# A chain of small VectorE and TensorE operations signals from its last update instead of from separate semaphore instructions

## The edit

A step's or pivot's last update carries the increment that the next product waits for; VectorE's wait for that update and its two increments go. The bank of the chain is opened once at the first link and released once after the last; the links between count on the semaphores `step_row` and `pivot_row`. Series terms, squares, the sums kept and divided in attention, low parts and expert sums are waited for by the bank's own read count, where before VectorE (ScalarE for the kept sums) waited for its own operation and then raised a second semaphore.

```diff
--- before.py
+++ after.py
...
             def denominators(l, g):
 
                 bank = open_bank(pe, (l, "D", g), SIDE_BANK)
-                pe.wait_ge(*on("sums_kept", (l, g)))
+                wait_read(pe, l, "A", g)
                 for t in range(NQ[l] // P):
                     done = mmul(bank[:, t * G:(t + 1) * G], oT[g][:, t * P:(t + 1) * P], pick, start=True, stop=True)
                 done.then_inc(*bank_filled((l, "D", g)))
...
 
             def schur_row(j):
 
-                bank = open_bank(pe, ("HH", j), HH_BANK)
+                bank = ps[:, HH_BANK, :]
                 if j == 0:
+                    open_bank(pe, ("HH",), HH_BANK)
                     pe.wait_ge(*on("first_constants_loaded"))
                     pe.wait_ge(*on("schur_constants_loaded"))
-                pe.wait_ge(*on("schur_reduced", j - 1))
+                    wait_read(pe, "gram", 0)
+                else:
+                    pe.wait_ge(*on("schur_reduced", j - 1))
                 mmul(bank[0:D, 0:D + 1], eye[0:D, j:j + 1].to_broadcast([D, D]), schur[:, j:j + D + 1], start=True,
-                     stop=True).then_inc(*bank_filled(("HH", j)))
+                     stop=True).then_inc(*(bank_filled(("HH",)) if j == D - 2 else sig("step_row", j)))
 
             def fixing_product(i):
 
...
 
             def pivot_row(j):
 
-                bank = open_bank(pe, ("LU", j), HH_BANK)
+                bank = ps[:, HH_BANK, :]
+                if j == 0:
+                    open_bank(pe, ("LU",), HH_BANK)
                 pe.wait_ge(*on("rows_reduced", j - 1))
-                mmul(bank[0:D, j:D], eye[0:D, j:j + 1].to_broadcast([D, D]), W[:, j:D], start=True, stop=True).then_inc(*bank_filled(("LU", j)))
+                mmul(bank[0:D, j:D], eye[0:D, j:j + 1].to_broadcast([D, D]), W[:, j:D], start=True, stop=True).then_inc(*(bank_filled(("LU",)) if j == D - 1 else sig("pivot_row", j)))
 
             def rotation_turned(k):
                 if k == 0:
...
 
             def series_product(i):
                 bank = open_bank(pe, ("series", i), SIDE_BANK)
-                pe.wait_ge(*on("series_term", i - 1))
+                if i:
+                    wait_read(pe, "series", i - 1)
+                else:
+                    pe.wait_ge(*on("norm_step", NORM_PARTS - 1))
                 for k in range(2):
                     done = mmul(bank[0:D, k * D:(k + 1) * D], xs[:, 1 - k, :], ex[:, k, :], start=True, stop=True)
                 done.then_inc(*bank_filled(("series", i)))
 
             def square_product(i):
                 bank = open_bank(pe, ("square", i), SIDE_BANK)
-                pe.wait_ge(*(on("squared", i - 1) if i else on("series_term", TAYLOR - 1)))
+                wait_read(pe, *(("square", i - 1) if i else ("series", TAYLOR - 1)))
                 for k in range(2):
                     done = mmul(bank[0:D, k * D:(k + 1) * D], ex[:, 1 - k, :], ex[:, k, :], start=True, stop=True)
                 done.then_inc(*bank_filled(("square", i)))
...
                 sp.dma_start(b2[:, l - 1, :], dram[LAYERS[l] + "_b2"][0].partition_broadcast(P)).then_inc(*dma("b2_loaded", l))
 
             def store_low(l, i):
-                sp.wait_ge(*on("low_part", (l, i)))
+                wait_read(sp, l, "QK", i)
                 for dst, src in stored(i, 1, part_l[i]):
                     sp.dma_start(dst, src).then_inc(*dma(f"low_part_stored_{i}", (l, i)))
 
...
             def keep_sums(l, g):
                 bank = filled(act, l, "A", g)
                 run(oT[g][:, 0:NQ[l]], bank[:, 0:NQ[l]], ACT.Copy).then_inc(*read(l, "A", g))
-                wait_read(act, l, "A", g)
-                act.sem_inc(*sig("sums_kept", (l, g)))
 
             def exponent(l, beat):
                 bank = filled(act, l, "S", beat)
...
                 v.scalar_tensor_tensor(out=part_l[i][0:rows, :], in0=bank[0:rows, :], scalar=qk_col[0:rows, l, i:i + 1],
                                        in1=part_h[i][0:rows, :].bitcast(F32), op0=ALU.mult if l == 1 else ALU.add,
                                        op1=ALU.subtract).then_inc(*read(l, "QK", i))
-                wait_read(dve, l, "QK", i)
-                dve.sem_inc(*sig("low_part", (l, i)))
 
             def keep_values(l, t):
                 bank = filled(dve, l, "V", t)
...
             def gram_kept(i):
                 bank = filled(dve, "gram", 0)
                 v.tensor_copy(schur[:, 0:D], bank[0:D, 0:D]).then_inc(*read("gram", 0))
-                wait_read(dve, "gram", 0)
-                dve.sem_inc(*sig("schur_reduced", -1))
 
             def step(j):
 
-                bank = filled(dve, "HH", j)
+                bank = ps[:, HH_BANK, :]
+                if j == D - 2:
+                    filled(dve, "HH")
+                else:
+                    dve.wait_ge(*on("step_row", j))
                 if j == 0:
                     dve.wait_ge(*on("schur_constants_loaded"))
                 weights, window = bank[0:D, 2 * D:3 * D], schur[:, j + 1:j + 1 + D]
                 lin_step(v.reciprocal(hh[:, 0:1], bank[0:D, 0:1]))
                 lin_step(v.scalar_tensor_tensor(out=weights, in0=hh[:, 0:1].to_broadcast([D, D]), scalar=limit[:, j:j + 1],
                                                 in1=bank[0:D, 1:D + 1], op0=ALU.max if j % 2 else ALU.min, op1=ALU.mult))
-                lin_step(v.scalar_tensor_tensor(out=window, in0=weights, scalar=schur[:, j:j + 1], in1=window, op0=ALU.mult, op1=ALU.subtract))
-                dve.sem_inc(*sig("schur_reduced", j))
-                dve.sem_inc(*read("HH", j))
+                v.scalar_tensor_tensor(out=window, in0=weights, scalar=schur[:, j:j + 1], in1=window, op0=ALU.mult,
+                                       op1=ALU.subtract).then_inc(*sig("schur_reduced", j))
+                if j == D - 2:
+                    dve.wait_ge(*on("schur_reduced", j))
+                    dve.sem_inc(*read("HH"))
 
             def fixing(i):
                 bank = filled(dve, "gram", 1) if i == 2 else filled(dve, "fix", i)
...
 
             def pivot(j):
 
-                bank = filled(dve, "LU", j)
+                bank = ps[:, HH_BANK, :]
+                if j == D - 1:
+                    filled(dve, "LU")
+                else:
+                    dve.wait_ge(*on("pivot_row", j))
                 y, p, later = bank[0:D, j:j + 1], pivots[:, j:j + 1], slice(j + 1, D)
                 lin_step(v.tensor_scalar(p, y, -0.5, y, ALU.is_ge, ALU.add))
                 if j < D - 1:
                     over = bank[0:D, D + j + 1:2 * D]
                     lin_step(v.reciprocal(hh[:, 1:2], p))
                     lin_step(v.tensor_scalar(over, bank[0:D, later], hh[:, 1:2], -1.0, ALU.mult, ALU.mult))
-                    lin_step(v.scalar_tensor_tensor(out=W[:, later], in0=over, scalar=W[:, j:j + 1],
-                                                    in1=W[:, later], op0=ALU.mult, op1=ALU.add))
-                dve.sem_inc(*sig("rows_reduced", j))
-                dve.sem_inc(*read("LU", j))
+                    v.scalar_tensor_tensor(out=W[:, later], in0=over, scalar=W[:, j:j + 1],
+                                           in1=W[:, later], op0=ALU.mult, op1=ALU.add).then_inc(*sig("rows_reduced", j))
+                else:
+                    dve.sem_inc(*read("LU"))
 
             def turn(k):
                 if k == 0:
...
                     lin_step(v.tensor_scalar(xs[:, 1, :], bank[0:D, 0:D], hs[0:D, 15:16], -1.0, ALU.mult, ALU.mult))
                     lin_step(v.scalar_tensor_tensor(out=ex[:, :, :], in0=bank[0:D, 0:D].unsqueeze(1).to_broadcast([D, 2, D]), scalar=0.0,
                                                     in1=e64.unsqueeze(1).to_broadcast([D, 2, D]), op0=ALU.mult, op1=ALU.add))
-                    dve.sem_inc(*sig("series_term", -1))
                 dve.sem_inc(*read("norm", part))
                 dve.sem_inc(*sig("norm_step", part))
 
...
                 pair = bank[0:D, 0:2 * D].rearrange("p (i n) -> p i n", i=2)
                 v.scalar_tensor_tensor(out=ex[:, :, :], in0=pair, scalar=over_k[:, i:i + 1],
                                        in1=e64.unsqueeze(1).to_broadcast([D, 2, D]), op0=ALU.mult, op1=ALU.add).then_inc(*read("series", i))
-                wait_read(dve, "series", i)
-                dve.sem_inc(*sig("series_term", i))
 
             def squaring(i):
                 bank = filled(dve, "square", i)
...
                 lin_step(v.tensor_tensor(more, pair, ex[:, :, :], ALU.subtract))
                 v.scalar_tensor_tensor(out=ex[:, :, :], in0=more, scalar=flags[:, i:i + 1], in1=ex[:, :, :],
                                        op0=ALU.mult, op1=ALU.add).then_inc(*read("square", i))
-                wait_read(dve, "square", i)
-                dve.sem_inc(*sig("squared", i))
 
             def center(c):
 
...
```

(16 more changed lines are left out.)

## The program it belongs to

```python
def _L1_cond_ref(x, cond, P, W, b):          # P is 288 x 64
    U, _ = jnp.linalg.qr(P)
    R = _rotation(cond, W, b)                # expm of a skew 64 x 64 matrix
    z = jnp.einsum('btn,nd->btd', x, U)
    z_rot = jnp.einsum('btd,bde->bte', z, R)
    return x + jnp.einsum('btd,nd->btn', z_rot - z, U)

def _attention(h, W_qkv, b_qkv, W_proj, b_proj):   # 16 heads of 18
    scores = jnp.einsum('blhd,bmhd->bhlm', q * scale, k)
    attn = jax.nn.softmax(scores, axis=-1)
    o = jnp.einsum('bhlm,bmhd->blhd', attn, v).reshape(b, l, c)
    return o @ W_proj + b_proj
```

## Baseline

| what | value |
|---|---|
| time, median of 3 (lowest to highest) | 691.19 us (690.34 to 693.2) |
| the profiled execution, its own time | 689.79 us |
| its span in the profile (core 1, the slowest) | 688.0 us |
| TensorE, VectorE, ScalarE, GpSimd busy | 575.9, 394.2, 271.3, 181.5 us |
| 37 to 52 us (first QR steps): TensorE busy, VectorE busy, granted clock | 9.36, 11.11 of 15 us, 0.54 |
| 87 to 196 us (attention of the first layer) | 99.03, 60.69 of 109 us, 0.90 |
| 216 to 386 us (experts, pivots, exponential) | 160.20, 111.95 of 170 us, 0.98 |

### One profiled run, no edit

How to read it: one execution, slowest core, us unless ns; L and a number is a source line. 1 busy time by engine, 2 the same in 40 slices (tenths; PEclk the granted TensorE clock), 3 DMA queues, 4 the chain that set the end, 5 groups by cost and what they waited for, 6 DMA issues and landing times.

```text
span 688.0 us, 9379 instructions; the slowest of 8 cores (672.4 to 688.0 us)
## 1 busy us (share of the span) xinstructions
PE 575.9 (84%) x3208; PEld 392.8 (57%) x3208; DVE 394.2 (57%) x1091; ACT 271.3 (39%) x431; POOL 181.5 (26%) x175
## 2 busy tenths in 40 slices
PE   4768489889998999899998895378999998667887
PEld 2445243445665677687776774254444687454467
DVE  5578556664435555767658647569661534557431
ACT  6401134333425434606326222204686370415733
POOL 2400033200013352634616314001331161203513
PEclk9968869998999999999999999579999999969999
DMA  7670851100312020331702300456220430452100
GB/s 186 163 199 7 163 121 43 48 24 23 110 33 88 0 79 1 98 118 35 217 1 72 95 12 8 125 169 133 71 62 19 124 95 12 127 149 62 44 1 19
DMA packets 28749, 54.28 MB, mean 79 GB/s; under 512 B 3578, under 2 KB 15262, under 8 KB 28702
## 3 DMA queue, kind: packets, MB, share of 16 engines
q1 hardware_dynamic: 27676, 51.97, 28.1%
q10 hardware_dynamic: 1026, 1.71, 0.9%
HBM read 45.47 MB, written 7.37 MB: 77 GB/s over the span
## 4 chain that ended last, share of the span: by engine, by line
PE 51%; DVE 25%; DMA 8%; ACT 7%; issue 6%; SPq 2%; DVEq 1%; POOL 0%; ACTq 0%
PE ps L591 6%; DVE mx L1501 4%; PE ps L571 4%; PE ps L478 4%; PE ps L538 3%; PE ps L479 3%; PE ps L480 3%; PE ps L622 3%; PE ps L850 3%; PE ps L852 2%; PE ps L851 2%; PE ps L564 2%; DMA qT<-xhat 2%; DMA kT<-parts 2%; DMA stage<-in_L_w 2%
## 5 line engine op out<-in xcount | busy, mean ns | idle before, releaser
L1501 DVE TENSOR_REDUCE mx<-ps 128x1 f32<-128x512 f32 x160 | 103.8, 686 | 50.2 <-PE ps L538 42.0
L1334 ACT ACTIVATE pT<-ps 128x512 f32<-128x512 f32 x160 | 90.4, 597 | 104.2 <-PE ps L571 98.9
L1159 POOL TENSOR_TENSOR w_l<-stage,w_h 128x1152 fp32r<-128x1152 f32 (+1 forms) x21 | 49.9, 2380 | 201.5 <-ACT w_h L1277 201.5
L1165 POOL TENSOR_TENSOR hid_l<-hid,hid_h 128x512 fp32r<-128x512 f32 (+1 forms) x54 | 66.6, 1234 | 111.7 <-ACT hid_h L1372 111.0
L538 PE MATMUL ps<-kT,qT 128*128 128x512 f32 x160 | 69.6, 467 | 24.6 <-DMA kT<-parts 22.2
L571 PE MATMUL ps<-qT,kT 128*128 128x512 f32 (+1 forms) x192 | 67.3, 392 | 5.2 <-DMA qT<-xhat 4.3
L850 PE MATMUL ps<-w_h,hid_h 128*128 128x288 f32 x198 | 64.0, 323 | 2.2 <-DVE w_l L1472 2.2
L1370 ACT ACTIVATE hid<-ps,b 128x512 f32<-128x512 f32 (+1 forms) x54 | 35.1, 649 | 71.7 <-PE ps L482 71.7
L852 PE MATMUL ps<-w_h,hid_l 128*128 128x288 f32 x198 | 59.4, 300 | 0.0
L851 PE MATMUL ps<-w_l,hid_h 128*128 128x288 f32 x198 | 59.4, 300 | 0.0
L591 PE MATMUL ps<-pT,vals 128*32 128x512 f32 (+1 forms) x384 | 56.4, 562 | 1.9 <-ACT pT L1334 1.5
(11 more groups left out here) (256 smaller groups left out, 1062.6 us busy)
## 6 DMA issues: line engine op xcount, KB each, us to landing
stage<-in_L_w SPq DMA_DIRECT2D x24, 576.0 KB, 4.4
mod_columns<-in_mod_columns SPq DMA_DIRECT2D x6, 864.0 KB, 8.3
kT<-parts SPq DMA_DIRECT2D x12, 288.0 KB
stage<-in_L_w_qkv SPq DMA_DIRECT2D x6, 432.0 KB, 3.6
stage<-in_L_w SPq DMA_DIRECT2D x6, 432.0 KB, 4.8
qT<-parts SPq DMA_DIRECT2D x8, 288.0 KB
stage<-in_w_skew SPq DMA_DIRECT2D x6, 384.0 KB, 4.0
mod_gate<-in_mod_gate SPq DMA_DIRECT2D x6, 324.0 KB, 10.1
```

The costliest lines, as they stand in the source:

```text
L1165: gp.tensor_tensor(hid_l[:, m, 0:n], hid[m % 3][:, 0:n], hid_h[:, m, 0:n].bitcast(F32), ALU.subtract).then_inc(*sig("hidden_low", (l, e, m)))
L1334: run(pT[:, step % 2, j * N:(j + 1) * N], bank, ACT.Exp, scale=SCALE).then_inc(*read(l, "S", beat))
L1501: v.tensor_reduce(mx[g % 2][:, t * G + j:t * G + j + 1], bank, AX_X, ALU.max).then_inc(*read(l, "M", k))
```

## Measured

New time over old: 0.965, so faster.

The changed kernel took 666.0 us (665.8 to 677.03 in 4 runs) beside 690.77 us for the kernel before: a ratio of 0.965, 95% interval 0.9602 to 0.9698. That is faster by 24.8 us, where 684 us had been forecast with 678 as the lower bound. A second, later set of 4 runs gave 671.3 us beside 689.4 us, ratio 0.9719 (0.9672 to 0.9766), or 18.1 us. Both lie outside the forecast range.

The account below looks back on a forecast made before the run. In-order TensorE was taken to be held up by side-chain products awaiting VectorE, which sets the pace in some beats. Steps 5.8, pivots 1.5 and perhaps 2 us made 9.3, cut to about 7: 684 us, range 678 to 689.

Parts of the forecast that it names:

- the number of links on the path: QR steps and pivots: 29 waits (24.0 us) and 10 waits (4.7 us) cost TensorE; the rest of 63 and 64 hidden.
- The price of a link: End of each link: product released in about 0.05 us, not 0.20, so 0.15 gone; VectorE's next maximum gains some 0.2.
- Gains were to be taken by what ends next: Products of other lines and the keys' load (22.2 us in two waits) take some: 9.3 us becomes about 7.
- sum of 9.3 us: Whole kernel: 29 step waits at 0.2 us (5.8), 10 pivots at 0.15 (1.5), perhaps 2 more on the path.
- The sites outside the chain: Series, squares, denominators, low-part stores, with steps holding up a maximum but no product: perhaps 2 us on the path.
- The fear of a lower clock: Longer pauses before transfers lower TensorE's granted clock for a few microseconds: 693 us; slower by over 0.5% had chance 0.05.

## Afterwards

### Why the prediction was wrong in size

The prediction had the direction and the mechanism: a product that stands in line behind VectorE's wait and semaphore instructions holds up TensorE, and VectorE's own next operation is held up as well. It put the gain at 7 us (684 us, range 678 to 689); the kernel took 666.0 us in one set of runs and 671.3 us in another, 24.8 and 18.1 us below the kernel before.

**The main cause.** The side chain has 127 links, 63 steps and 64 pivots; each is a product of TensorE and a few operations of VectorE, the last of which updates the matrix. Behind this update VectorE waited for it and then ran two semaphore instructions, and this piece lay on the path in far more links than TensorE's waits showed. With the own wait alone put back into the changed kernel, the mean of the cores rose from 660.5 and 662.9 us (two sets) to 665.9 us; with one semaphore instruction added to that, to 671.2 us; with the second one and a bank opened for each link, to 677.8 us; the kernel before has 681.4 us. The cleanest two comparisons lie within one set of runs each: with the ends of the links as before and all else changed the kernel took 14.9 us more than the changed one (677.8 and 662.9 us), and with the links alone changed it took 16.3 us less than the kernel before (665.0 and 681.3 us). So the ends of the links are worth about 15 to 17 us of 18.5 to 20.9, and the two semaphore instructions about 12 of them (5.3 and 6.6 us; the second figure holds TensorE's second wait too, and was taken across two chips).

**A part of it is the clock.** The mean granted clock of the cores was 0.927 before and 0.939 and 0.938 after. It was still 0.940 with the own wait put back, 0.933 with one semaphore instruction and 0.928 with both. In the two stretches with the chain (start to last step, first to last pivot) the idle time of TensorE fell by 13.4 us and its busy time by 7.8 us, for the same products (medians of the cores). In the stretch of the pivots cores with the same clock of 0.99 can be compared: 152.4 us before, 145.6 after, so 6.8 of the 8.7 us there are not the clock. In the steps no such pair of cores was isolated, and the share of the clock stays open. That the clock rises because the pauses are shorter was not tested; it rose in every set of runs of the change.

**The step that failed: the number of links on the path.** The prediction took the 29 steps and 10 pivots at which TensorE's matrix products sat idle, 28.7 us in all, and called the rest of the 127 hidden. The chain of waits of the kernel before passes through the last update of 36 steps and 31 pivots. For the pivots the miss was largest: 10 at 0.15 us, 1.5 us, were forecast, and the stretch went from 152.9 to 144.2 us, 8.7 us. TensorE was busy for 94% of this stretch, which reads like a stage that TensorE limits; yet three VectorE operations of the pivot held 14.2% of the chain of waits from the first to the last pivot. More of the waiting showed in the idle time of the weight loads, which stand ahead of each product. Waits of the weight loads (PEld) in the kernel before, 216 to 370 us: what waited, for what, total us, times, longest us.

```profile
PEld ps L690 <- DVEq L1735: 13.4, 26, 1.3
PEld ps L690 <- issue: 10.9, 38, 0.7
```

The first line is the one put down to VectorE: 13.4 us in 26 places, against the 4.7 us in 10 places of the products themselves. The second is idle time that nothing in the profile explains. The same view after the change, 198 to 343 us:

```profile
PEld ps L695 <- issue: 14.7, 55, 0.4
PEld ps L695 <- DVE schur L1740: 4.2, 9, 0.8
```

Of this 4.2 us in 9 places are put down to VectorE, 9.2 us less than before, for 8.7 us gained in the stretch. The unexplained idle time grew from 10.9 to 14.7 us while the kernel got faster, so it is not read as a link on the path. After the change the chain of waits passes through 10 pivots and 19 steps (24 to 26 steps on the other cores).

**The price of a link was also too low for VectorE.** It was put at 0.15 us for a product and 0.2 us for VectorE, taken as alternatives. The first came true (0.20 to 0.04 us from the update's end to the product). The second did not: in the beats of the first attention where VectorE alternates between a step and a row maximum, the maximum started 0.52 us after the update's start before, and 0.20 or 0.29 us after it now, as it may even start while the update of 0.28 us is still running. The beat went from 1.63 us to 1.37 in the mean, so 0.26 us. An estimate from these numbers: 36 steps at 0.26 us are 9.4 us (the stretch with the steps fell by 12.3 us in the first set and by 10.0 in the second, with a higher clock in both), and 31 pivots at the same price are 8.1 us (6.8 measured at the same clock). The estimate is of the right size, but no more: that a pivot on the path has the price of a step was not measured, and links are still on the path after the change.

**Gains were to be taken by what ends next.** The prediction cut its sum of 9.3 us to 7 for this. Little was taken: TensorE's waits for the keys' load stayed at 22.2 and 23.0 us and simply came earlier, the two layers behind the rotation took 282.3 and 282.8 us, and about one microsecond was given back around the rotation.

**The sites outside the chain.** These are the series terms, squares, sums and stores of low parts. The prediction gave them, together with the steps that hold up a maximum only, 2 us. Changed alone, the outside sites gave a ratio of 0.9967 (0.9921 to 1.0014), which is not told from none, and 3.6 us in the mean of the cores; the kernel with only the steps and pivots changed took 671.23 us and 2.1 to 4.5 us more in the mean than the fully changed one. The size was of the right order.

**The fear of a lower clock** did not come true: the granted clock of the slowest core was 0.923 before and 0.941 after, and in the first attention it was 0.98 (core 5, 87 to 156.9 us) where the same core had 0.96 before (87 to 165.9 us) and the slowest core 0.90 (core 1, 87 to 196 us). The clock rose and so added to the gain, where the prediction had feared a loss.

**What a semaphore costs.** The Trainium skill, "VectorE: DVE Perf Modes", section "The DRAIN you can't avoid", reports eight copies that take the same time with a semaphore after each as with one after the last, so that "the semaphore costs nothing extra here". For the update's own increment this case does not contradict it: update and increment are one instruction. For a wait on the own update and for separate semaphore instructions the traces here decide otherwise: from the update's start to the start of the next maximum they have 0.31 us with the wait, 0.42 with the wait and one instruction, 0.52 with two, against 0.20 and 0.29 with none. The Trainium skill, "Perfetto Trace Analysis", section "Sequencer-only Instruction (DRAIN, etc)", says that the profiler reports only the execution of such an instruction, and neither its wait nor the propagation of its update. The trace fits this: the instruction is recorded with 0.03 us and costs 0.11 us on VectorE.

What stays open is how the 6.6 us between one semaphore instruction and the old chain divide between the second instruction and TensorE's second wait, beyond the run in which the second wait alone, on a semaphore that had long been there, left the pivots at 144.3 us (144.2 in the changed kernel). Open too is how much of the gain in the steps is the clock.

### What to carry to other kernels

Count the links of a chain between two engines on the path, in the chain of waits and in the weight loads' waits for the other engine, and not only in the idle time of the matrix products: an engine that is 94% busy can still be held up by the 0.24 us that another engine spends behind each of its updates. Let the last operation of a link carry the increment, keep a bank open over the whole chain so that one semaphore serves, and price each separate semaphore instruction at about 0.1 us on VectorE, not at its recorded 0.03 us. When cores of one run differ by 8 to 16 us, compare kernels by the mean of the cores as well as by the slowest, put the granted clock beside each time, and run the changed kernel twice before reading a difference of 4 us.

### What the runs showed of the hardware

A semaphore instruction of VectorE is recorded with 0.03 us and moved the next VectorE operation by 0.11 us (0.31 to 0.42), and two moved it by 0.21 (to 0.52). An update of 0.28 us with nothing behind it let the next operation start 0.20 or 0.29 us after the update's own start. A second wait of TensorE that was long fulfilled lengthened the way from update to product from 0.04 to 0.14 us where TensorE waited for the link; the pivots took 144.3 us with it and 144.2 without, the steps 158.6 against 156.8 and 159.1. The same changed kernel took 144.2 us for the pivots on cores with a granted clock of 1.00 and 145.6 us on cores with 0.99.
